# Per-head attention on tiles of the TensorE array: scores in 64x64 tiles, the value product turned round in 64x32 tiles

**Profiler page.** How to read it: one execution, slowest core, us unless ns; L and a number is a source line. 1 busy time by engine, 2 the same in 40 slices (tenths; PEclk the granted TensorE clock), 3 DMA queues, 4 the chain that set the end, 5 groups by cost and what they waited for, 6 DMA issues and landing times.

```text
span 211.7 us, 5701 instructions
## 1 busy us (share of the span) xinstructions
PE 189.4 (89%) x2018; PEld 153.4 (72%) x2018; DVE 160.3 (76%) x405; ACT 122.2 (58%) x217; POOL 90.2 (43%) x117
## 2 busy tenths in 40 slices
PE   0575389999999999999999999999999999999962
PEld 0454366687887888887878878888878778788751
DVE  6464656869878878878888797788788787868782
ACT  6412159667567486576676584865766765848210
POOL 8101447843825706708528347167075180300300
PEclk9996589999999999999999999999999999999997
DMA  5910000000010010000100100100001001001011
GB/s 115 226 30 0 3 2 0 0 3 0 5 26 3 0 29 0 12 13 0 25 0 0 25 0 0 25 0 5 20 0 25 0 0 28 0 3 25 3 25 26
DMA packets 3613, 3.71 MB, mean 18 GB/s; under 512 B 1408, under 2 KB 3200, under 8 KB 3600
## 3 DMA queue, kind: packets, MB, share of 16 engines
q1 hardware_dynamic: 3408, 3.48, 6.9%
q0 software_dynamic: 32, 0.03, 0.4%
q10 hardware_dynamic: 160, 0.02, 0.1%
HBM read 1.96 MB, written 1.57 MB: 17 GB/s over the span
## 4 chain that ended last, share of the span: by engine, by line
PE 80%; DVE 7%; issue 3%; SPq 3%; ACT 3%; DMA 3%; POOL 0%; DVEq 0%
PE bank L729 20%; PE bank L696 12%; PE bank L788 10%; PE bank L752 9%; PE bank L769 8%; PE bank L739 5%; PE bank L704 5%; PE bank L709 5%; PE bank L687 3%; DMA b_col<-in_L_conv_ln_b 3%; SPq L233 2%; DVE gn_stats L448 1%; ACT vdiag L394 1%; PE bank L797 1%; DVE att L543 1%
## 5 line engine op out<-in xcount | busy, mean ns | idle before, releaser
L729 PE MATMUL bank<-z_sb,xdiag 128*128 128x256 f32 x192 | 51.7, 391 | 1.0 <-ACT z_sb L388 0.8
L394 ACT ACTIVATE vdiag<-bank 64x512 f32<-64x512 f32 x48 | 28.5, 593 | 23.6 <-PE bank L704 21.5
L516 DVE SCALAR_TENSOR_TENSOR gated<-bank,v_const,gate 128x128 f32<-128x128 f32 x96 | 29.3, 347 | 16.6 <-PE bank L739 15.9
L388 ACT ACTIVATE z_sb<-bank 128x512 f32<-128x512 f32 x48 | 28.4, 599 | 17.7 <-PE bank L696 17.7
L729 PEld LDWEIGHTS bank<-z_sb,xdiag 128*128 128x128 f32 x192 | 33.4, 189 | 6.9 <-ACT z_sb L388 1.2
L529 DVE TENSOR_TENSOR shifts<-bank,row_max 128x512 f32<-128x512 f32 x48 | 33.2, 692 | 2.0
L696 PE MATMUL bank<-xsplit,wz 128*128 128x512 f32 x96 | 34.1, 442 | 0.4 <-DVE xsplit L490 0.4
L524 DVE TENSOR_REDUCE row_max<-bank 128x8 f32<-128x512 f32 x48 | 32.7, 681 | 1.2 <-PE bank L729 1.2
L416 ACT ACTIVATE probsT<-bank 128x512 f32<-128x512 f32 x48 | 28.5, 594 | 7.1 <-PE bank L752 6.6
L300 POOL TENSOR_TENSOR xn<-xn,ln_neg 128x256 f32<-128x256 f32 x11 | 6.7, 612 | 57.7 <-DVE ln_neg L479 57.7
L287 POOL TENSOR_TENSOR gate<-gate,ones 128x1024 f32<-128x1024 f32 x12 | 22.7, 1892 | 19.4 <-ACT gate L402 19.4
(11 more groups left out here) (92 smaller groups left out, 234.4 us busy)
## 6 DMA issues: line engine op xcount, KB each, us to landing
x_sb<-in_x SPq DMA_DIRECT2D x6, 256.0 KB, 6.2
out_y<-x_sb SPq DMA_DIRECT2D x24, 64.0 KB, 2.0
wqk_in<-in_L_conv_wq SPq DMA_DIRECT2D x1, 64.0 KB, 6.3
wqk_in<-in_L_conv_wk SPq DMA_DIRECT2D x1, 64.0 KB, 6.6
w_in<-in_L_conv_wv SPq DMA_DIRECT2D x1, 64.0 KB, 4.3
w_in<-in_L_conv_wg SPq DMA_DIRECT2D x1, 64.0 KB, 4.6
wo_sb<-in_L_conv_wo SPq DMA_DIRECT2D x2, 32.0 KB
mask_tok<-in_L_conv_msa_mask ACTq DMA_DIRECT2D x2, 12.0 KB, 2.8
```

The source lines that it names most:

```text
L388: nc.scalar.activation(z_sb[:, b, int(u[1]), :], src[:], ACT.Copy).then_inc(done, 1)
L394: copied = nc.scalar.activation(vdiag[r * S:r * S + S, b, t:t + 2, :, r * A:r * A + A].rearrange("p t h a -> p (t h) a"), src[r * S:r * S ...
L516: held = nc.vector.scalar_tensor_tensor(out=gated[:, kn % 2, h2, :], in0=back_bank(kn, last)[:, h2 * P:(h2 + 1) * P], scalar=v_const[:, h2 ...
L729: done = nc.tensor.matmul(SCORE[k % 2][:, r * HP * S:(r + 1) * HP * S], xdiag[:, b, i, r, :], z_sb[:, b, :, c:c + S], start=True, stop=True)
```

**Old kernel.**

| what | value |
|---|---|
| median of three runs | 214.47 us |
| the profiled execution, its own time | 213.5 us |
| span in its profile, mean granted TensorE clock | 211.7 us, 0.969 |
| TensorE matmul busy (PE) | 189.4 us, 89% |
| TensorE weight load busy (PEld) | 153.4 us, 72% |
| VectorE busy (DVE) | 160.3 us, 76% |
| ScalarE busy (ACT) | 122.2 us, 58% |
| GpSimd busy (POOL) | 90.2 us, 43% |
| the chain of waits, by engine | PE 80%, DVE 7%, issue 3%, ACT 3%, DMA 3% |
| busy in the stretch from 80 to 120 us | PE 40.00, PEld 32.57, DVE 33.32, ACT 25.94, POOL 22.20 |

**Task.**

```python
x = x + _L0_conv_ref(_gn(x), ...)
...
x = _layernorm(x, ln_g, ln_b)
gate = jax.nn.sigmoid((x @ wg + bg).reshape(*shp, H, AC))
q = (x @ wq).reshape(*shp, H, AC) * factor
k = (x @ wk).reshape(*shp, H, AC)
v = (x @ wv).reshape(*shp, H, AC)
aff = jnp.einsum('brshc,brthc->brhst', q, k) + bias
w = jax.nn.softmax(aff, axis=-1)
out = jnp.einsum('brhst,brthc->brshc', w, v) * gate
out = out.reshape(*shp, H * AC) @ wo + bo
```

**Change tried.** The score product no longer uses a block-diagonal operand: each of four products reads 64 partitions and writes 64 partitions, one for each pair of head half (h2) and column (r). Its two result banks are now one buffer for h2 = 0 and 1 that every tile uses. The value product is turned round: `v` is the stationary operand with 32 columns and the probabilities move, in 16 products of 64 columns, and 8 more products with a matrix of twos give the softmax sums on all 32 partitions of a head. The result has channels on the partitions, so the transposes of the result are gone; VectorE's reciprocal now runs on 256 values for each partition, followed by one multiplication and one product with gate + 1. The constant of `v` is added by GpSimd to `v` itself, where GpSimd added 1 to the gate before. One pipeline stage is gone (the projection is for tile k-3), and the units of a group are spread anew over the four slots.

```diff
-LAG_TURN, LAG_MIX, LAG_BACK, LAG_OUT = 1, 2, 3, 4
-DRAIN = LAG_OUT - 1
+LAG_TURN, LAG_MIX, LAG_OUT = 1, 2, 3
+DRAIN = LAG_OUT
 
 USES = ["split", "z0", "z1", "z2", "z3", "v0", "v1", "gate0", "gate1"]
 
-SLOT_USES = [[[("v0", 0)], [("v1", 0)], []], [[("gate0", 0)], [("gate1", 0)], [("split", 1)]],
-             [[], [("z0", 1)], [("z1", 1)]], [[("z2", 1)], [("z3", 1)], []]]
+SLOT_USES = [[[], [("gate0", 0), ("gate1", 0), ("split", 1)]], [[("z0", 1), ("z1", 1)], []],
+             [[("z2", 1), ("z3", 1)], []], [[], [("v0", 1), ("v1", 1)]]]
...
-        xdiag = sb("xdiag", [P, GPI, TPG, 2, P])
+        xt = sb("xt", [P, GPI, TOK])
         z_sb = sb("z_sb", [P, GPI, HP, TOK])
-        vdiag = sb("vdiag", [P, GPI, TPG, H, VW])
+        v_sb = sb("v_sb", [P, GPI, 2, TPG, HP * A])
+        v_row = sb("v_row", [P, HP * A])
+        b_rep = sb("b_rep", [C, P])
+        twos = sb("twos", [P, A])
         gate = sb("gate", [P, GPI, 2, TOK])
 
         row_max = sb("row_max", [P, 2, H])
         shifts = sb("shifts", [P, 2, HP, 2, S])
         probsT = sb("probsT", [P, 2, HP, P])
-        recip = sb("recip", [P, 2, HP, 2])
-        att = sb("att", [P, 2, 2, HP, A])
+        recip = sb("recip", [P, 2, 2, P])
+        att = sb("att", [P, 2, 2, P])
         gated = sb("gated", [P, 2, 2, P])
...
-            def raise_gate(it, n):
-                for u in ("gate0", "gate1"):
+            def offset_v(it, n):
+                for m in range(2):
+                    u = f"v{m}"
                     pool.wait_ge(emptied[place(u, n)], through(u, it, n))
-                nc.gpsimd.tensor_tensor(gate[:, n, :, :], gate[:, n, :, :],
-                                        ones[:, 0:1].unsqueeze(2).broadcast_to([P, 2, TOK]), op=ALU.add).then_inc(gate_raised, 1)
-
-            def layer_norm(it, n, gates=None):
+                    for r in range(2):
+                        two_tiles = v_sb[:, n, r, 2 * m:2 * m + 2, :]
+                        added = nc.gpsimd.tensor_tensor(two_tiles, two_tiles, v_row[:].unsqueeze(1).broadcast_to([P, 2, HP * A]),
+                                                        op=ALU.add)
+                    added.then_inc(v_ready, 1)
...
-                    for h2 in range(2):
-                        rows = slice(h2 * C, h2 * C + LAST)
-                        if h2 == 1:
+                        act.wait_ge(xt_set, 1)
+                    for r in range(2):
+                        rows = slice(r * C, r * C + LAST)
+                        if r == 1:
                             act.wait_ge(split_ready, g + 1)
-                        copied = nc.scalar.activation(xdiag[rows, b, :, :, h2 * S:h2 * S + S].rearrange("p t r s -> p (t r) s"),
-                                                      src[rows, :].rearrange("p (n s) -> p n s", s=S), ACT.Copy)
+                        copied = nc.scalar.activation(xt[rows, b, :], src[rows, :], ACT.Copy)
...
-                    if isinstance(it, int) and it == 0:
-                        act.wait_ge(vdiag_set, 3)
                     for r in range(2):
-                        copied = nc.scalar.activation(
-                            vdiag[r * S:r * S + S, b, t:t + 2, :, r * A:r * A + A].rearrange("p t h a -> p (t h) a"),
-                            src[r * S:r * S + S, :].rearrange("p (n a) -> p n a", a=A), ACT.Copy)
+                        for h2 in range(2):
+                            copied = nc.scalar.activation(
+                                v_sb[h2 * S:h2 * S + S, b, r, t:t + 2, :].rearrange("p t (q a) -> p (t q) a", a=A),
+                                src[r * S:r * S + S, :].rearrange("p (n h a) -> p n h a", h=2, a=A)[:, :, h2, :], ACT.Copy)
                     copied.then_inc(done, 1)
...
-                    for kn in tiles_of(k, LAG_BACK, first, last):
-                        n = TPI * it + kn
-                        b, t = (kn // TPG) % 2, kn % TPG
-                        dve.wait_ge(att_turned, n + 1)
-                        if t == 0:
-                            dve.wait_ge(gate_raised, GPI * it + kn // TPG + 1)
-                        if positive(n - 1):
-                            dve.wait_ge(projected, n - 1)
-                        for h2 in range(2):
-                            held = nc.vector.scalar_tensor_tensor(
-                                out=gated[:, kn % 2, h2, :], in0=back_bank(kn, last)[:, h2 * P:(h2 + 1) * P],
-                                scalar=v_const[:, h2:h2 + 1], in1=gate[:, b, h2, t * P:(t + 1) * P],
-                                op0=ALU.add, op1=ALU.mult)
-                        held.then_inc(gated_ready, 1)
 
                     if k < TPI:
                         dve.wait_ge(scores_done, j + 1)
-                        nc.vector.reduce_max(row_max[:, k % 2, :], SCORE[k % 2][:].rearrange("p (n t) -> p n t", t=S),
+                        by_head = scores[:, :, 0:HP * S].rearrange("p h (q t) -> p h q t", q=HP)
+                        nc.vector.reduce_max(row_max[:, k % 2, :].rearrange("p (h q) -> p h q", h=2), by_head,
                                              axis=AXIS.X).then_inc(max_ready, 1)
                         dve.wait_ge(max_ready, j + 1)
                         if positive(j - 1):
                             dve.wait_ge(turned, j - 1)
                         nc.vector.tensor_tensor(
-                            shifts[:, k % 2, :, :, :].rearrange("p q r t -> p r q t"),
-                            SCORE[k % 2][:].rearrange("p (r q t) -> p r q t", r=2, q=HP),
-                            row_max[:, k % 2, :].rearrange("p (r q) -> p r q", r=2).unsqueeze(3).broadcast_to([P, 2, HP, S]),
+                            shifts[:, k % 2, :, :, :].rearrange("p q h t -> p h q t"), by_head,
+                            row_max[:, k % 2, :].rearrange("p (h q) -> p h q", h=2).unsqueeze(3).broadcast_to([P, 2, HP, S]),
                             op=ALU.subtract).then_inc(shifted, 1)
 
                     for kn in tiles_of(k, LAG_MIX, first, last):
                         n = TPI * it + kn
-                        mix = mix_bank(kn, last)[:, 0:HP * VW].rearrange("p (q v) -> p q v", v=VW)
+                        b, t = (kn // TPG) % 2, kn % TPG
                         dve.wait_ge(mixed, n + 1)
-                        nc.vector.reciprocal(recip[:, kn % 2, :, :], mix[:, :, 2 * A:VW]).then_inc(recip_ready, 1)
+                        nc.vector.reciprocal(recip[:, kn % 2, :, :], mix[:, :, P:2 * P]).then_inc(recip_ready, 1)
                         dve.wait_ge(recip_ready, n + 1)
+                        nc.vector.tensor_tensor(att[:, kn % 2, :, :], mix[:, :, 0:P], recip[:, kn % 2, :, :],
+                                                op=ALU.mult).then_inc(att_ready, 1)
+                        dve.wait_ge(att_ready, n + 1)
+                        if t == 0:
+                            for u in ("gate0", "gate1"):
+                                dve.wait_ge(emptied[place(u, kn // TPG)], through(u, it, kn // TPG))
                         if positive(n - 1):
-                            dve.wait_ge(att_turned, n - 1)
-                        nc.vector.tensor_tensor(
-                            att[:, kn % 2, :, :, :].rearrange("p r q a -> p q r a"),
-                            mix[:, :, 0:2 * A].rearrange("p q (r a) -> p q r a", r=2),
-                            recip[:, kn % 2, :, :].unsqueeze(3).broadcast_to([P, HP, 2, A]),
-                            op=ALU.mult).then_inc(att_ready, 1)
+                            dve.wait_ge(projected, n - 1)
+                        nc.vector.scalar_tensor_tensor(
+                            out=gated[:, kn % 2, :, :], in0=gate[:, b, :, t * P:(t + 1) * P], scalar=1.0,
+                            in1=att[:, kn % 2, :, :],
+                            op0=ALU.add, op1=ALU.mult).then_inc(gated_ready, 1)
...
-                        if positive(j - 1):
-                            pe.wait_ge(shifted, j - 1)
+                        if positive(j):
+                            pe.wait_ge(shifted, j)
+                        pe.nop(nofuse=True)
+                        for h2 in range(2):
+                            rows = slice(h2 * C, h2 * C + C)
+                            for r in range(2):
+                                c = i * P + r * S
+                                done = nc.tensor.matmul(
+                                    scores[r * S:r * S + S, h2, 0:HP * S].rearrange("p (q t) -> p q t", q=HP),
+                                    xt[rows, b, c:c + S], z_sb[rows, b, :, c:c + S], start=True, stop=True)
+                        done.then_inc(scores_done, 1)
+
+                    for kn in tiles_of(k, LAG_MIX, first, last):
+                        n = TPI * it + kn
+                        b, t = (kn // TPG) % 2, kn % TPG
+                        pe.wait_ge(probsT_ready, n + 1)
+                        if t % 2 == 0:
+                            pe.wait_ge(v_ready, 2 * (GPI * it + kn // TPG) + t // 2 + 1)
```

(94 more changed lines are left out.)

72 lines of the change are left out of this document (13 added, 59 removed).

**Forecast.** TensorE was taken to bound the loop, busy for all 40.00 us from 80 to 120 us. Its terms summed to -0.32 us a tile, -15 us over 48; VectorE takes back 4 to 5 us, giving 204 us, range 192 to 228.

**Outcome.** New time over old: 1.248, so slower.

The changed kernel takes 269.21 us (median of 4 runs, 267.04 to 272.85) against 214.53 us for the kernel before. The ratio is 1.248, with a 95% interval of 1.240 to 1.257: a quarter slower. The span of the profiled execution is 265.2 us at a mean granted clock of 0.926.

A forecast was written before the change was run, and what follows sets the result against it.

The forecast's parts named there:

- VectorE's sum: VectorE, per tile: gate product from 0.61 to about 0.42 us, reciprocal from 0.20 to at least 0.42; total near 3.1 us.
- The way named for a slower kernel: VectorE's reciprocal of 256 values costs 1.7 us, VectorE needs about 4.3 us per tile, kernel takes about 250 us.
- TensorE's three terms: TensorE, per tile: scores -0.53 us, transposes of the result -0.22, value product (16 to 48 records) +0.43; sum -0.32 us.
- TensorE's gain: TensorE: -0.32 us for a tile, -15 us over 48; VectorE with its waits takes back 4 to 5 us.
- The score buffer shared by all tiles costs nothing: Score step on TensorE: no cost, 0 us, as the shift of a tile ends well before the next scores.

**Why the prediction was wrong.**

The prediction said 204 us with a range of 192 to 228, and faster as the likeliest; 269.21 us was measured, against 214.5 before.

**The main cause is the reciprocal on VectorE.** The turned-round value product needs the softmax sums on every partition of a head and for every token, so the change takes the reciprocal of 256 values for each partition and tile where there were 8. It takes 1.748 us, not 0.205, in each of 48 tiles: 74 us more VectorE work. With a plain copy of the same 256 values in its place (0.413 us) the changed kernel took 223.08 us, so the division's price is 46 of the 55 us lost. With the reciprocal over 128 values it took 237.37 us. With the 256-value reciprocal put into the kernel before and nothing else changed, that one took 284.78 us.

**The step that failed** was VectorE's sum: the reciprocal was put at "at least the 0.42 us that a multiplication of the same 256 values takes", "or some tenths more", which left VectorE at 3.1 us for a tile, just under TensorE. It costs 6.2 ns a value, measured at 8, 128 and 256 values, against about 1.7 ns a value in the whole duration of the multiplication (0.425 us over 256), and VectorE then needs 4.4 us for a tile. The profile before held a weak hint: 0.205 us for 8 values, where a tensor_scalar of 4 values took 0.170 us. Read as a price per value this difference is 9 ns, (205 - 170) / 4, far above a multiplication's, though the two operations also differ in other ways. The Trainium skill, "VectorE: DVE Perf Modes", section "First, the fixed hardware budget", says that the reciprocal is an iterative divide on the first slices of the pipe "with a repeat count of 8". The runs agree in direction: the slope is several times that of other operations.

**The way named for a slower kernel was the right one.** It put the reciprocal at 1.7 us, VectorE at 4.3 us for a tile and the kernel at about 250 us. The operation came out at 1.75 us. In the stretch from 80 to 120 us VectorE was busy for 37.17 of the 40 us, and a tile took 4.75 us (a group of four took 19.00 us, from 108.65 to 127.65), so VectorE's work was 4.4 us for a tile, and 0.3 us of waits came on top. The 250 us left them out, which accounts for most of the 19 us by which the kernel took longer than that. This way had been given too small a weight, with 0.25 for all ways of becoming slower.

**TensorE's three terms had the right signs, but their sum was too large.** Forecast for a tile were -0.53 us for the scores, -0.22 us for the transposes left out and +0.43 us for the value product, together -0.32 us. The score step went to 0.59 us from 1.06 in about half of the tiles and 0.87 in the others, so by some 0.35 us on the mean; the prediction had taken the larger of the two for all. The transposes went (-0.22), and the value product with its sums takes 0.76 us, where its step was 0.47 (+0.29). Yet with the division left out TensorE's own work was 3.51 us for a tile (busy for 36.63 of 40 us, 3.83 us for a tile), and 3.65 before: -0.14 us, 7 us over 48 tiles where 15 were booked. The three terms by themselves give -0.28 us, so other steps of TensorE grew by about 0.14 us.

One place where they grow is shown by the tiled scores alone, put into the kernel before: that gave only 2.4 us (212.00 us). The transposes of the result behind the scores went from 0.22 to 0.37 us, though their input was ready, because their first weight load no longer ran beside the scores; and TensorE idled 4.9 us longer before the two steps, 1.3 us of it for the score buffer and 1.2 us for VectorE's division. That a change of tile shape between two steps is what keeps the weight load back is a reading of the trace that no run tested.

**TensorE's gain was also mis-booked as a gain of the kernel.** With the division left out the kernel was still 4% slower than before (223.08 us). TensorE, which had been busy without a break, then waited 0.32 us for each tile, more than it had gained. The largest waits were 7.7 us for the exponential, which stands between two TensorE steps, in half of the tiles with only one short score step to cover it, and 5.4 us for the gates, which share ScalarE's queue with the copies of `v`. Leaving out the products for the sums as well cut TensorE's busy time from 186.3 to 176.5 us and did not help (224.23 us); halving ScalarE's copies of `v` brought 4.3 us.

**"The score buffer shared by all tiles costs nothing"** held in the changed kernel: among TensorE's waits there, and in that kernel without the division, none is for the shift of the scores. It did not hold in the kernel before with tiled scores, where TensorE waited 1.3 us for it. The reason given, that the shift ends well before the next scores, is not what the profile before showed: at 101.34 us the shift ended and at 101.39 us the next scores began, in the other of two buffers.

**What to carry to other kernels.**

Before a change that multiplies the number of values in one kind of operation, price that operation per value from two sizes; a small instance hides the slope behind its fixed part. A reciprocal on VectorE belongs on the smallest form of the data, and is spread out by the multiplication that reads it, not before, as in the kernel before; whether that can be had with the value product turned round was not tried. And when one engine is busy all the time and a second one for 83%, taking work off the first yields only what the waits between the two allow: follow the result of a tile through all engines before the sum is made. Where a step gets another tile shape, look also at what the step behind it then takes.

**What the runs showed of the hardware.**

- VectorE's reciprocal in fp32 took 0.205, 0.947 and 1.748 us for 8, 128 and 256 values for each partition, 6.2 to 6.3 ns for each further value; a copy of 256 values out of PSUM took 0.413 us.
- Small products on TensorE were cheaper than feared: 24 fp32 products of 64 and 128 columns on 64x32 tiles, 48 records with their weight loads, took 0.76 us from the first start to the next step, 15.8 ns for each record. The Trainium skill, "TensorEngine Tiling (Array Packing)", section "Instruction Overhead", gives an overhead of about 60 cycles for each matmul on Trainium2; at the full 2.4 GHz that is 25 ns, an estimate. A product here took more (31.7 ns), but a single record less.
- The weight load of a 128x128 transpose started 0.13 us ahead of it, beside the product before it, where that one had the same tile shape, and only together with it behind a product on 64x64 tiles. The step was 0.22 us in the first case and 0.37 us in the second.
- VectorE's gate product, now with both inputs in SBUF, took 0.43 us alone and up to twice that beside GpSimd. In the kernel after:

```profile
124.14 2.99 POOL L290 TENSOR_TENSOR v_sb<-v_sb,v_row 128x256 f32<-128x256 f32 x4 [0.81 <-ACT v_sb L385]
```

```profile
124.30 0.85 DVE L518 SCALAR_TENSOR_TENSOR gated<-gate,att 128x256 f32<-128x256 f32 x1
```

It was 0.85 us while GpSimd added to `v` (the first row), and 0.43 us at 128.63, with GpSimd idle. The mean over 48 is 0.512 us. The Trainium skill, "GPSIMD Engine Reference", section "Specifications", says that GpSimd's way into SBUF is shared with VectorE and that VectorE instructions with two SBUF inputs contend for it; the two rows, which overlap from 124.30 us on, agree.
